# Layer 1's experts: VectorE makes the low part of the next turned rows between the second and the third instruction of the phases' wrap

## The chip, the core and the metric

The kernel runs on one core of a Trainium2 chip. The time is the device time of one execution in microseconds (us). The core has TensorE (PE; its weight loads are listed apart as PEld), VectorE (DVE), ScalarE (ACT), GpSimd (POOL) and SyncE (SP, which issues DMAs). Each engine works through its own list of instructions in order, and waits on semaphores that other engines raise.

## The reference, cut to what matters

The program has two layers, each with an attention half `s` and a mixture-of-experts half that gates it, `x = x + s * silu(ffn(norm(x)))`. Layer 0's attention is a gated linear recurrence, layer 1's is causal softmax attention with 16 heads. The part that the change touches is layer 1's mixture of experts:

```python
scores = jnp.einsum('btd,nd->btn', x, router_w) + router_bias
topv, topi = jax.lax.top_k(scores, TOPK)          # 2 of 16 experts
weights = jax.nn.softmax(topv, axis=-1)
mag = jnp.einsum('td,ndh->tnh', fx, bank_mag)
freq = jnp.einsum('td,ndh->tnh', fx, bank_freq)
hidden = jnp.tanh(mag) * jnp.cos(jax.nn.softplus(freq) + 0.1 + bank_phase[None, :, :])
out_all = jnp.einsum('tnh,nhd->tnd', hidden, bank_down)
...
out = out * jax.lax.rsqrt(jnp.mean(out * out, axis=-1, keepdims=True) + EPS) * norm_w
```

There are 4,096 tokens of 128 features, 16 experts with 256 hidden features each, and 2 experts for each token.

## The kernel before, in words

Tokens are sorted by expert into blocks of 128 rows, and four blocks make a group, so a tile is 128 x 512 or, for both halves of the hidden features, 128 x 1024. Layer 1 has 20 groups. A common walk (`walk`) is run once for each engine and calls that engine's own part of every step, so the order in which `walk` names the steps is the order of every engine's list. Nothing else sets the order.

In layer 1's loop over `g` in 0 to 20 (here called lap `g`) the steps are: `turn` of the next group `g + 1`; `ffn1` parts 0 and 1 of group `g`; a few fifths of the softmax attention (`mha`); `ffn1` part 2, which is the down product of group `g - 1`; more attention; and `wrap(g)`.

- `turn`: PE turns the rows of a group into a bank of PSUM (L609). ACT copies them to bf16, the high part (`hi`, L1062). DVE subtracts that from the bank and so makes the low part (`lo`, L1560), and raises `x_lo`. The bank is free after that, and the low part is read by the up products of the next lap.
- `ffn1` parts 0 and 1, on PE: for each expert block the up products in three bf16 passes (L654 to L656), into a bank for `mag` and a bank for `freq`. On ACT (`hidden1`): tanh of `mag` (L1092), |freq| (L1093). On DVE (`relu1`): max(freq, 0) (L1608). After the first half of this, ACT takes the sine of the group before (`sine1`, L1109); after the second half it loads another function table (L861) and makes the softplus in two passes (`softplus1`, L1100 and L1102).
- POOL adds the phases to the relu's output (L1893).
- `wrap`, on DVE: three instructions that bring the phase into one period for the sine. A scalar_tensor_tensor scales and adds (L1595), a tensor_scalar rounds by adding a large number (L1597), and a second scalar_tensor_tensor subtracts the rounded number (L1599). Each waits for the one before by the semaphore `f1_wrap`. The sine of the group waits for the third.
- POOL multiplies tanh by the sine (L1898), PE makes the down product (L684), ACT moves it out (L1128), and POOL scatters it to DRAM.
- The attention's steps on PE take their PSUM banks from the same ring of eight in turn: scores in one orientation (L736, L739), their maxima on DVE (L1701), scores in the other (L759 to L766), exponentials on ACT (L1199), and so on. A step that takes a bank waits until the last reader of that bank is done, so the scores L736 can wait for `lo`, and the scores L759 for `relu1`.

Of the kernel before, what the change touches and what calls it, by code (L numbers as in the profile page):

```python
# [10 lines left out]
ALU = mybir.AluOpType  # L11
# [6 lines left out]
INV2PI = 0.15915494309189535  # L18
MAGIC = 12582912.0
# [30 lines left out]
def pieces(g):  # L50

    return (slice(0, 1024),) if g < 19 else (slice(0, 512), slice(512, 1024))
# [6 lines left out]
def build(nc, A, out):  # L59
    with ExitStack() as ctx:  # L60
# [7 lines left out]
        def sig(name, per=1):  # L68
            return Sig(ctx.enter_context(nc.semaphore(name)), per)
# [73 lines left out]
        rbuf = [sb(1024) for _ in range(2)]  # L143
# [5 lines left out]
        ub = [xnf[:, 2048 + 1024 * i:3072 + 1024 * i] for i in range(2)]  # L149
# [100 lines left out]
        f1_act, f1_relu, f1_phase, f1_soft = sig("f1_act", 4), sig("f1_relu", 2), sig("f1_phase", 2), sig("f1_softplus", 2)  # L250
        f1_wrap, f1_sin, f1_h = sig("f1_wrap", 3), sig("f1_sin"), sig("f1_h")
# [38 lines left out]
        def walk(do):  # L290

            def mha(a, b):

                for i in range(a, b):
                    if i % 5 < 3:
                        do["mha1"](i // 5, i % 5)
                    else:
                        do["mha2"](i // 5, i % 5 - 3)
            do["setup"]()
            for g in range(NG + 5):  # L300
                do["norm"](0, g)
                if g == 4:
                    do["set_gates"]()
            for part in range(3):
                do["gla"](-1, part)
            do["silus"](0, 2)
            do["route"](0)
            do["silus"](2, NG)
            for part in range(3):
                do["gla"](0, part)  # L310
            for t in range(1, 7):
                for part in range(3):
                    do["scatter"](0, 3 * (t - 1) + part, 18)
                    if t == 1 and part == 0:
                        do["set_later"]()
                    do["gla"](t, part)
                for c in range(8 * (t - 1) // 6, 8 * t // 6):
                    do["w1"](c)
                if t == 1:
                    do["route_end"](0)  # L320
            do["begin"](0)
            do["turn"](0, 0)
            for g in range(19):
                t = TICKS[g]
                if g + 1 < 18:
                    do["turn"](0, g + 1)
                if t:
                    do["gla"](t, 0)
                do["ffn0"](g, 0)
                do["ffn0"](g, 1)  # L330
                if t:
                    do["gla"](t, 1)
                do["ffn0"](g, 2)
                if t:
                    do["gla"](t, 2)
            do["mha_begin"]()
            for g in range(NG + 5):
                do["join"](0, g)
                if g >= 2:
                    do["norm"](1, g - 2)  # L340
                if g >= 5:
                    mha(5 * (g - 5) // 2, 5 * (g - 4) // 2)
                if g >= 2:
                    do["norm_end"](g - 2)
            do["route"](1)
            do["route_end"](1)
            for t in range(7):
                for e in range(18 * t // 7, 18 * (t + 1) // 7):
                    do["scatter"](1, e, 18)
                    mha(20 + e, 21 + e)  # L350
                do["mf"](t)
            do["mf"](7)
            do["begin"](1)
            do["turn"](1, 0)
            done, left = 38, 41
            for g in range(21):
                if g + 1 < 20:
                    do["turn"](1, g + 1)
                do["ffn1"](g, 0)
                do["ffn1"](g, 1)  # L360
                n = -(-left // (19 - g)) if g < 19 else g - 19
# [15 lines left out]
        def _(eng):  # L377
# [470 lines left out]
            def nothing(*_):  # L848
# [1 line left out]

            walk({"setup": nothing, "set_gates": nothing, "set_later": nothing, "norm": norm, "norm_end": norm_end, "gla": gla, "route": route, "route_end": route_end, "silus": silus, "scatter": nothing, "w1": w1,
                  "turn": turn, "ffn0": ffn0, "mha_begin": all_banks, "join": nothing, "last_join": nothing, "mha1": mha1, "mha2": mha2,
                  "mf": nothing, "begin": nothing, "wrap": nothing, "ffn1": ffn1, "end": nothing})

        @block.scalar
        def _(eng):
# [389 lines left out]
            def nothing(*_):  # L1246
                pass

            walk({"setup": nothing, "set_gates": nothing, "set_later": nothing, "norm": norm, "norm_end": norm_end, "gla": gla, "route": route, "route_end": route_end, "silus": silus, "scatter": nothing, "w1": w1,
                  "turn": hi, "ffn0": ffn0, "mha_begin": nothing, "join": join, "last_join": last_join, "mha1": mha1, "mha2": mha2,  # L1250
                  "mf": mf, "begin": nothing, "wrap": nothing, "ffn1": ffn1, "end": nothing})

        @block.vector
        def _(eng):
            tt, ts, stt, cp = eng.tensor_tensor, eng.tensor_scalar, eng.scalar_tensor_tensor, eng.tensor_copy
# [326 lines left out]
            def ffn0(g, part):  # L1582
                if part < 2 and g < 18:
                    hidden0(g, part)
                if part == 2 and g >= 1:
                    biased0(g - 1)

            def wrap1(g):
                if g == 20:
                    return  # L1590
                for p, cs in enumerate(pieces(g)):
                    U, R = ub[g % 2][:, cs], rbuf[g % 2][:, cs]
                    eng.wait_ge(*f1_soft.at(g, 2 * p + 1))
                    eng.wait_ge(*f1_phase.at(g))
                    stt(R, U, INV2PI, R, ALU.mult, ALU.add).then_inc(f1_wrap.sem, 1)  # L1595
                    eng.wait_ge(*f1_wrap.at(g, 3 * p))
                    ts(U, R, MAGIC, None, ALU.add).then_inc(f1_wrap.sem, 1)  # L1597
                    eng.wait_ge(*f1_wrap.at(g, 3 * p + 1))
                    stt(U, U, MAGIC, R, ALU.subtract, ALU.subtract).then_inc(f1_wrap.sem, 1)  # L1599

            def relu1(g, p):
                R, cs = rbuf[g % 2], slice(512 * p, 512 * p + 512)
# [140 lines left out]
            def nothing(*_):  # L1743
# [1 line left out]

            walk({"setup": setup, "set_gates": set_gates, "set_later": set_later, "norm": norm, "norm_end": norm_end, "gla": gla, "route": route, "route_end": route_end, "silus": nothing, "scatter": nothing, "w1": w1,
                  "turn": lo, "ffn0": ffn0, "mha_begin": mha_begin, "join": join, "last_join": last_join, "mha1": mha1, "mha2": mha2,
                  "mf": mf, "begin": nothing, "wrap": wrap1, "ffn1": ffn1, "end": nothing})

        @block.gpsimd  # L1750
        def _(eng):
# [170 lines left out]
            def nothing(*_):  # L1922
# [1 line left out]

            walk({"setup": setup, "set_gates": nothing, "set_later": nothing, "norm": norm, "norm_end": nothing, "gla": gla, "route": route, "route_end": nothing, "silus": nothing, "scatter": scatter, "w1": nothing,
                  "turn": nothing, "ffn0": experts0, "mha_begin": nothing, "join": nothing, "last_join": last_join, "mha1": nothing, "mha2": nothing,
                  "mf": nothing, "begin": begin, "wrap": nothing, "ffn1": experts1, "end": nothing})

        @block.sync
        def _(eng):  # L1930
# [96 lines left out]
            def nothing(*_):  # L2027
# [1 line left out]

            walk({"setup": setup, "set_gates": nothing, "set_later": nothing, "norm": nothing, "norm_end": nothing, "gla": nothing, "route": route, "route_end": nothing, "silus": nothing, "scatter": nothing, "w1": nothing,  # L2030
                  "turn": nothing, "ffn0": experts0, "mha_begin": mha_begin, "join": join, "last_join": last_join, "mha1": nothing,
                  "mha2": nothing, "mf": mf, "begin": begin, "wrap": nothing, "ffn1": experts1, "end": end})


def _layout(v):
# [57 lines left out]
```

## Time and profile before

| what | us |
|---|---|
| median of 3 runs | 1055.73 |
| lowest and highest of them | 1053.32 and 1060.38 |
| the profiled execution's own time | 1056.45 |
| its span in the trace | 1054.6 |
| layer 1's expert loop, 676 to 1012 of the span | 336.0 |
| busy over the whole span: PE, DVE, ACT, POOL | 760.9, 638.3, 643.9, 448.6 |

The page gives shares over the span, while stages differ: the walk from 0 to 422 us is layer 0, then the join and the second norm to 554, the routing of layer 1 to 676, the expert loop that the change touches to 1012, and the last join. A row of a timeline has the start in us, the duration in us, the engine, the line of the kernel, the operation, its output and input shapes, and in brackets how long the engine was idle before it and which engine and line released it. Start plus duration is the end; the next instruction of an engine may start a little before that. A row of the chain of waits has the start, the duration, and the engine and line.

### The profile page before, as it was taken

What the parts mean: (1) busy time and instruction counts of PE and PEld (TensorE: products, weight loads), DVE (VectorE), ACT (ScalarE), POOL (GpSimd) and SP (SyncE); (2) the same over time, 40 slices, a digit from 0 to 9 for tenths busy, and PEclk for the clock granted to TensorE, in tenths of its full rate; (3) what the DMA queues carried; (4) which work ended last, traced back from release to release, by engine and by line L of the source; (5) the groups of instructions that cost most, each with busy time, mean ns of one, the idle gap of its engine ahead of it and who ended that gap; (6) DMA issues with size and microseconds to landing.
All of it is one profiled execution on the core that took longest, in us unless ns stands there. A gap on an engine that the chain in (4) does not pass through costs nothing.

```text
span 1054.6 us, 22559 instructions
## 1 busy us (share of the span) xinstructions
PE 760.9 (72%) x8773; PEld 590.4 (56%) x8780; DVE 638.3 (61%) x1142; ACT 643.9 (61%) x1227; POOL 448.6 (43%) x463
## 2 busy tenths in 40 slices
PE   3845766999989896078772687687778877888660
PEld 3534444788878886055551445456666766666540
DVE  7766433666766743776577545465566566566447
ACT  4445333786686654456441444575868878868766
POOL 3265555134434546100003666223556656546632
PEclk9967666999999999578695877688889999889875
DMA  9611111111111111600001522200111111110053
GB/s 314 258 39 55 52 41 38 42 32 44 44 38 47 41 47 37 185 1 1 1 2 42 179 77 67 79 12 21 32 36 37 32 41 36 29 37 27 19 150 110
DMA packets 62363, 63.87 MB, mean 61 GB/s; under 512 B 7378, under 2 KB 52322, under 8 KB 62132
## 3 DMA queue, kind: packets, MB, share of 16 engines
q1 hardware_dynamic: 53300, 43.99, 14.3%
q0 software_dynamic: 8960, 18.43, 5.4%
q8 instruction: 73, 1.20, 0.5%
q14 instruction: 30, 0.25, 0.1%
HBM read 31.84 MB, written 30.55 MB: 59 GB/s over the span
## 4 chain that ended last, share of the span: by engine, by line
PE 42%; ACT 22%; DVE 16%; issue 12%; another core or an unknown queue 4%; DMA 1%; POOL 1%; SPq 1%; ACTq 0%; DVEq 0%
ACT arena L1199 4%; PE bank L766 4%; PE bank L713 4%; PE bank L684 3%; ACT L861 3%; PE bank L668 3%; DVE arena L1476 3%; PE bank L778 2%; ACT arena L1109 2%; PE bank L759 2%; PE bank L401 2%; PE bank L481 2%; PE bank L654 2%; PE bank L739 2%
## 5 line engine op out<-in xcount | busy, mean ns | idle before, releaser
L1852 POOL DMA_INDIRECT ys<-arena x152 | 161.6, 1063 | 217.0 <-ACT arena L1128 68.4
L1833 POOL DMA_INDIRECT xs<-arena x128 | 126.7, 990 | 73.0 <-issue 33.0
L1199 ACT ACTIVATE arena<-bank 128x512 f32<-128x512 f32 x192 | 98.9, 600 | 90.8 <-PE bank L766 59.2
L1701 DVE TENSOR_REDUCE arena<-bank 128x2 bf16<-128x512 f32 (+1 forms) x192 | 119.1, 681 | 55.8 <-PE bank L739 50.5
L654 PE MATMUL bank<-arena 128*128 128x128 bf16 x608 | 106.7, 220 | 18.1 <-DVE arena L1506 11.0
L656 PE MATMUL bank<-arena 128*128 128x128 bf16 x608 | 106.6, 220 | 0.0
L655 PE MATMUL bank<-arena 128*128 128x128 bf16 x608 | 106.6, 220 | 0.0
L861 ACT ACT_TABLE_LOAD x72 | 92.4, 1283 | 1.3
L1689 DVE SCALAR_TENSOR_TENSOR arena<-arena,bank 128x512 bf16<-128x512 bf16 x64 | 46.2, 745 | 73.8 <-ACT arena L1172 70.4
L654 PEld LDWEIGHTS bank<-arena 128*128 x608 | 60.3, 99 | 23.8 <-issue 20.9
L713 PE MATMUL bank<-arena 128*128 128x256 f32 x256 | 66.6, 407 | 0.8 <-issue 0.8
L684 PE MATMUL bank<-arena 128*128 x320 | 52.0, 330 | 15.8 <-POOL arena L1898 13.7
L684 PEld LDWEIGHTS bank<-arena 128*128 128x128 f32 x320 | 50.8, 246 | 19.0 <-issue 18.3
L1790 POOL TENSOR_TENSOR arena<-arena 128x4 f32<-128x4 f32 x16 | 16.2, 1011 | 103.0 <-DVE arena L1300 85.0
L655 PEld LDWEIGHTS bank<-arena 128*128 x608 | 59.7, 98 | 0.3
L656 PEld LDWEIGHTS bank<-arena 128*128 x608 | 59.6, 98 | 0.1
L736 PE MATMUL bank<-arena 32*128 32x256 bf16 (+1 forms) x512 | 23.3, 278 | 47.1 <-DVE arena L1689 14.8
L1898 POOL TENSOR_TENSOR arena<-arena 128x1024 f32<-128x1024 f32 x19 | 44.5, 2344 | 29.0 <-ACT arena L1109 25.5
L713 PEld LDWEIGHTS bank<-arena 128*128 128x128 f32 x256 | 49.9, 205 | 8.9 <-issue 2.5
L481 PE MATMUL bank<-arena 128*128 128x256 bf16 x128 | 40.6, 317 | 13.4 <-issue 12.4
L766 PE MATMUL bank<-arena 128*128 128x256 bf16 (+1 forms) x192 | 48.3, 388 | 0.1
L1608 DVE TENSOR_SCALAR arena<-bank 128x512 f32<-128x512 f32 x40 | 27.6, 689 | 34.3 <-ACT arena L1093 32.9
(229 smaller groups left out, 2049.1 us busy)
## 6 DMA issues: line engine op xcount, KB each, us to landing
xs<-arena SPq DMA_DIRECT2D x19, 516.0 KB, 9.2
arena<-xs SPq DMA_DIRECT2D x38, 258.0 KB
arena<-ys SPq DMA_DIRECT2D x32, 256.0 KB, 5.1
arena<-in_MF SPq DMA_DIRECT2D x8, 512.0 KB
ys<-arena POOLq DMA_INDIRECT x152
arena<-in_x SPq DMA_DIRECT2D x8, 256.0 KB, 5.5
arena<-in_W SPq DMA_DIRECT2D x8, 256.0 KB
xs<-arena POOLq DMA_INDIRECT x128
```

Of the source, the lines that this page charges most:

```text
L481: mm(o, Wqk0[:, 0, c], X[:, 0, :], stop=False)
L654: mm(o, hi, b[:, 0, c4], stop=False)
L655: mm(o, hi, b[:, 1, c4], start=False, stop=False)
L656: i = mm(o, lo, b[:, 0, c4], start=False)
L684: i = mm(k[:, 128 * j:128 * j + 128], tb[g % 2][:, h0:h0 + 128], D, start=(c == 0), stop=(c == 1))
L713: j = mm(k[:, 256 * z:256 * z + 256], Wqk[:, c:c + 128], xnT[:, 256 * b:256 * b + 256])
L766: mm(kv_[:, :, 0:128], identb, bc(negtb, 1, [128, len(gs), 128]), start=False).then_inc(m_s2.sem, 1)
L861: eng.preload_act_table_set(name)
L1199: act(PT[kt_][:, i, gs[0]:gs[0] + len(gs), :], bank_of["s2", b, n, i][:, :].rearrange("p (g q) -> p g q", q=w), ACT.Exp, scale=8 ** -0.5). ...
L1701: red(negM[b % 2][:, u, 32 * i + gs[0]:32 * i + gs[0] + len(gs)], kv_, op=ALU.max, negate=True).then_inc(m_max.sem, 1)
L1833: eng.indirect_dma_start(xs[l][:, :], bass.IndirectOffsetOnAxis(ap=slot_i[l][:, m:m + 1], axis=0), xrow[:, t, :], None).then_inc(rows_move ...
L1852: eng.indirect_dma_start(ys[l][:, :], bass.IndirectOffsetOnAxis(ap=yid[g % 4][:, j:j + 1], axis=0), y[:, 128 * j:128 * j + 128], None).the ...
```

## The change

The walk gets a new step, `wrapped(g - 1)`, right behind `turn` of lap `g`. The first two instructions of the wrap of groups 0 to 18 stay where they were, at the end of their lap. The third is moved into the new step, in the next lap, behind that lap's `turn`. Group 19's wrap, in two halves, moves as a whole into lap 20's step. All other engines have nothing to do in the new step. No instruction is added, removed or changed, and no wait.

```diff
             for g in range(21):
                 if g + 1 < 20:
                     do["turn"](1, g + 1)
+                do["wrapped"](g - 1)
                 do["ffn1"](g, 0)
...
+            def wrap_rounded(g, p, cs):
+                U, R = ub[g % 2][:, cs], rbuf[g % 2][:, cs]
+                eng.wait_ge(*f1_soft.at(g, 2 * p + 1))
+                eng.wait_ge(*f1_phase.at(g))
+                stt(R, U, INV2PI, R, ALU.mult, ALU.add).then_inc(f1_wrap.sem, 1)
+                eng.wait_ge(*f1_wrap.at(g, 3 * p))
+                ts(U, R, MAGIC, None, ALU.add).then_inc(f1_wrap.sem, 1)
+
+            def wrap_rest(g, p, cs):
+                U, R = ub[g % 2][:, cs], rbuf[g % 2][:, cs]
+                eng.wait_ge(*f1_wrap.at(g, 3 * p + 1))
+                stt(U, U, MAGIC, R, ALU.subtract, ALU.subtract).then_inc(f1_wrap.sem, 1)
+
             def wrap1(g):
-                if g == 20:
-                    return
-                for p, cs in enumerate(pieces(g)):
...
+                if g < 19:
+                    wrap_rounded(g, 0, pieces(g)[0])
+
+            def wrapped1(g):
+                if 0 <= g < 19:
+                    wrap_rest(g, 0, pieces(g)[0])
+                elif g == 19:
+                    for p, cs in enumerate(pieces(g)):
+                        wrap_rounded(g, p, cs)
+                        wrap_rest(g, p, cs)
```

The first place is VectorE's list from the end of lap 6 into lap 7. Before, `lo` of group 8 (L1560) stands behind all three instructions of wrap 6:

```order
L1722 TENSOR_TENSOR arena<-bank,arena 128x128 [waits m_y]
L1595 SCALAR_TENSOR_TENSOR arena<-arena 128x1024 [waits f1_phase,f1_softplus]
L1597 TENSOR_SCALAR arena<-arena 128x1024 [waits f1_wrap]
L1599 SCALAR_TENSOR_TENSOR arena<-arena 128x1024 [waits f1_wrap]
L1560 SCALAR_TENSOR_TENSOR arena<-bank,arena 128x512 [waits x_hi1]
L1608 TENSOR_SCALAR arena<-bank 128x512 [waits f1_wrap,f1_act]
L1608 TENSOR_SCALAR arena<-bank 128x512 [waits f1_act]
```

In the same place of VectorE's list in the changed kernel, the wrap is L1593, L1595 and L1600, `lo` is L1561 and the relu is L1621:

```order
L1735 TENSOR_TENSOR arena<-bank,arena 128x128 [waits m_y]
L1593 SCALAR_TENSOR_TENSOR arena<-arena 128x1024 [waits f1_phase,f1_softplus]
L1595 TENSOR_SCALAR arena<-arena 128x1024 [waits f1_wrap]
L1561 SCALAR_TENSOR_TENSOR arena<-bank,arena 128x512 [waits x_hi1]
L1600 SCALAR_TENSOR_TENSOR arena<-arena 128x1024 [waits f1_wrap]
L1621 TENSOR_SCALAR arena<-bank 128x512 [waits f1_wrap,f1_act]
L1621 TENSOR_SCALAR arena<-bank 128x512 [waits f1_act]
```

`lo` and the wrap's third instruction have changed places; nothing else has moved. This exchange stands 18 times in the list, for the wraps of groups 0 to 17.

The second place is VectorE's list in the last two laps, where there is no group left to turn. In the changed kernel wraps 18 and 19 stand there as they did before:

```order
L1593 SCALAR_TENSOR_TENSOR arena<-arena 128x1024 [waits f1_phase,f1_softplus]
L1595 TENSOR_SCALAR arena<-arena 128x1024 [waits f1_wrap]
L1600 SCALAR_TENSOR_TENSOR arena<-arena 128x1024 [waits f1_wrap]
L1621 TENSOR_SCALAR arena<-bank 128x512 [waits f1_wrap,f1_act]
L1621 TENSOR_SCALAR arena<-bank 128x512 [waits f1_act]
L1593 SCALAR_TENSOR_TENSOR arena<-arena 128x512 [waits f1_phase,f1_softplus]
L1595 TENSOR_SCALAR arena<-arena 128x512 [waits f1_wrap]
L1600 SCALAR_TENSOR_TENSOR arena<-arena 128x512 [waits f1_wrap]
```

Here the order is the old one: the wrap's three instructions follow one another, since no `lo` is there to go between them.

## Rows read from the trace of the kernel before

**Rows 1.** The page's chain that ended last, by engine, over the whole span.
```profile
PE 42%; ACT 22%; DVE 16%; issue 12%; another core or an unknown queue 4%; DMA 1%; POOL 1%; SPq 1%; ACTq 0%; DVEq 0%
```

**Rows 2.** Busy us by engine (PE, PEld, DVE, ACT, POOL), PEclk, DMA, of the loop.
```profile
676.00:1012.00 336.00, 264.43 (x3229) 209.93 (x3228) 199.53 (x300) 261.08 (x402) 171.74 (x156) 0.89 0.11 31
```

**Rows 3.** The chain of waits, part of laps 1 to 3: start, duration, engine, line.
```profile
720.00 1.24 DVE arena L1599
721.26 1.06 ACT arena L1109
...
727.93 0.75 DVE arena L1689
...
757.49 1.23 DVE arena L1595
```

**Rows 4.** Waits from 676 to 1012: us in total, times, the longest.
```profile
PE bank L759 <- DVE arena L1608: 17.3, 9, 2.4
PE bank L736 <- DVE arena L1560: 14.0, 11, 2.2
...
ACT arena L1109 <- DVE arena L1599: 5.7, 8, 1.3
```

**Rows 5.** Timeline of VectorE from wrap 1 into lap 2.
```profile
719.27 0.69 DVE L1597 TENSOR_SCALAR arena<-arena 128x1024 f32<-128x1024 f32 x1
720.00 1.23 DVE L1599 SCALAR_TENSOR_TENSOR arena<-arena 128x1024 f32<-128x1024 f32 x1
721.14 0.69 DVE L1560 SCALAR_TENSOR_TENSOR arena<-bank,arena 128x512 bf16<-128x512 f32 x1
721.74 0.68 DVE L1608 TENSOR_SCALAR arena<-bank 128x512 f32<-128x512 f32 x1
```

**Rows 6.** Timeline of ScalarE: sines of groups 1, 6 and 18.
```profile
721.26 1.06 ACT L1109 ACTIVATE arena<-arena 128x1024 f32<-128x1024 f32 x1 [0.29 <-DVE arena L1599]
...
807.84 1.06 ACT L1109 ACTIVATE arena<-arena 128x1024 f32<-128x1024 f32 x1 [1.08 <-DVE arena L1599]
...
995.06 1.06 ACT L1109 ACTIVATE arena<-arena 128x1024 f32<-128x1024 f32 x1 [1.26 <-DVE arena L1599]
```

**Rows 7.** Timeline of VectorE: the end of wrap 4.
```profile
773.62 0.69 DVE L1597 TENSOR_SCALAR arena<-arena 128x1024 f32<-128x1024 f32 x1
774.35 1.24 DVE L1599 SCALAR_TENSOR_TENSOR arena<-arena 128x1024 f32<-128x1024 f32 x1
```

**Rows 8.** Timeline of ScalarE: `hi` of group 6 and the sine of group 4.
```profile
773.04 0.64 ACT L1062 ACTIVATE arena<-bank 128x512 bf16<-128x512 f32 x1
...
775.97 1.06 ACT L1109 ACTIVATE arena<-arena 128x1024 f32<-128x1024 f32 x1
```

**Rows 9.** Timeline of ScalarE: `hi` of group 12 and the sine of group 10.
```profile
867.81 0.63 ACT L1062 ACTIVATE arena<-bank 128x512 bf16<-128x512 f32 x1
...
870.72 1.06 ACT L1109 ACTIVATE arena<-arena 128x1024 f32<-128x1024 f32 x1
```

**Rows 10.** Timeline of VectorE: wrap 10's second instruction and `lo` of group 12.
```profile
866.30 0.69 DVE L1597 TENSOR_SCALAR arena<-arena 128x1024 f32<-128x1024 f32 x1
...
868.47 0.69 DVE L1560 SCALAR_TENSOR_TENSOR arena<-bank,arena 128x512 bf16<-128x512 f32 x1 [0.22 <-ACT arena L1062]
```

**Rows 11.** Timeline of TensorE: scores of lap 5, down products of laps 10 and 15.
```profile
776.34 0.40 PE L736 MATMUL bank<-arena 32*128 32x256 bf16 x8 [0.94 <-DVE arena L1560]
...
778.87 0.62 PE L759 MATMUL bank<-arena 32*128 32x256 bf16 x8 [1.59 <-DVE arena L1608]
...
859.87 2.20 PE L684 MATMUL bank<-arena 128*128 x16
...
938.46 3.62 PE L684 MATMUL bank<-arena 128*128 x16
```

**Rows 12.** Half-microsecond windows in laps 10 and 15, columns as in rows 2.
```profile
860.50:861.00 0.50, 0.50 (x6) 0.50 (x6) 0.00 (x0) 0.50 (x2) 0.00 (x0) 1.00 0.00 0
...
939.00:939.50 0.50, 0.50 (x4) 0.50 (x4) 0.00 (x0) 0.50 (x2) 0.00 (x0) 0.50 0.07 21
```

More of the change, by code:

```diff
@@ L852, in _ @@
                   "turn": turn, "ffn0": ffn0, "mha_begin": all_banks, "join": nothing, "last_join": nothing, "mha1": mha1, "mha2": mha2,
-                  "mf": nothing, "begin": nothing, "wrap": nothing, "ffn1": ffn1, "end": nothing})
+                  "mf": nothing, "begin": nothing, "wrap": nothing, "wrapped": nothing, "ffn1": ffn1, "end": nothing})
         @block.scalar
@@ L1250, in _ @@
                   "turn": hi, "ffn0": ffn0, "mha_begin": nothing, "join": join, "last_join": last_join, "mha1": mha1, "mha2": mha2,
-                  "mf": mf, "begin": nothing, "wrap": nothing, "ffn1": ffn1, "end": nothing})
+                  "mf": mf, "begin": nothing, "wrap": nothing, "wrapped": nothing, "ffn1": ffn1, "end": nothing})
         @block.vector
@@ L1586, in ffn0 @@
                     biased0(g - 1)
-            def wrap1(g):
-                if g == 20:
-                    return
-                for p, cs in enumerate(pieces(g)):
[L1592 to L1599, printed above, removed]
+            def wrap_rounded(g, p, cs):
[9 more added lines that the diff above has]
+                stt(U, U, MAGIC, R, ALU.subtract, ALU.subtract).then_inc(f1_wrap.sem, 1)
+            def wrap1(g):
+                if g < 19:
[7 more added lines that the diff above has]
+                        wrap_rest(g, p, cs)
             def relu1(g, p):
@@ L1747, in _ @@
                   "turn": lo, "ffn0": ffn0, "mha_begin": mha_begin, "join": join, "last_join": last_join, "mha1": mha1, "mha2": mha2,
-                  "mf": mf, "begin": nothing, "wrap": wrap1, "ffn1": ffn1, "end": nothing})
+                  "mf": mf, "begin": nothing, "wrap": wrap1, "wrapped": wrapped1, "ffn1": ffn1, "end": nothing})
         @block.gpsimd
@@ L1926, in _ @@
                   "turn": nothing, "ffn0": experts0, "mha_begin": nothing, "join": nothing, "last_join": last_join, "mha1": nothing, "mha2": nothing,
-                  "mf": nothing, "begin": begin, "wrap": nothing, "ffn1": experts1, "end": nothing})
+                  "mf": nothing, "begin": begin, "wrap": nothing, "wrapped": nothing, "ffn1": experts1, "end": nothing})
         @block.sync
@@ L2031, in _ @@
                   "turn": nothing, "ffn0": experts0, "mha_begin": mha_begin, "join": join, "last_join": last_join, "mha1": nothing,
-                  "mha2": nothing, "mf": mf, "begin": begin, "wrap": nothing, "ffn1": experts1, "end": end})
+                  "mha2": nothing, "mf": mf, "begin": begin, "wrap": nothing, "wrapped": nothing, "ffn1": experts1, "end": end})
 def _layout(v):
```

## The prediction

> **What bounds the kernel now.** I read the page's chain first. By engine it has no single owner: TensorE holds 42% of it, ScalarE 22%, VectorE 16% [rows 1]. So the stage decides, and I cut the trace there. The change touches the loop over layer 1's experts alone, 336.0 us long, where TensorE is busy for 264.43 us and ScalarE for 261.08, VectorE for only 199.53 [rows 2]. No engine is full; what counts is who waits for whom in a lap.
>
> The chain of waits inside the loop says that. In lap 2 it goes through the third instruction of the wrap (L1599 at 720.00), straight into the sine (L1109 at 721.26), on through ScalarE's tanh, table load and softplus, to VectorE's split of the attention's heads (L1689 at 727.93), through TensorE, and so to the next place where a wrap is on it (757.49) [rows 3]. The reader should see that the sine follows the wrap after 0.03 us: 720.00 + 1.23 = 721.23, and it starts at 721.26 [rows 5, 6]. In those laps every delay of the third instruction is a delay of the chain.
>
> The list of waits tells how often. ScalarE waits for L1599 in 8 places, 5.7 us in all [rows 4]. Four of these are 0.29 long (groups 1, 3, 8, 13), three are 1.08 (groups 6, 11, 16), and one, group 18, is 1.26 [rows 6]. In the other laps the sine comes later than the wrap, since ScalarE is still at work. The same list has what the change is good for: TensorE's scores L736 wait 11 times for `lo`, 14.0 us in all [rows 4].
>
> **The change, step by step.** Nothing is added or removed, and 18 times `lo` and the wrap's third instruction change places. I follow both.
>
> The spacing comes from one stretch of VectorE. An instruction that waits for the one before starts 0.73 us after it (719.27 to 720.00, the first lasting 0.69). One that does not starts 0.60 after an instruction of the same length (721.14 to 721.74) [rows 5]. So after the change `lo` starts 0.60 behind L1597 and the third instruction 0.60 behind `lo`: 1.20 in place of 0.73, a slip of 0.47 us. `lo` itself came 1.87 behind L1597 (719.27 to 721.14) and now comes 0.60 behind it, 1.27 earlier. The relu behind both comes 0.13 earlier (1.87 + 0.60 = 2.47 before, 1.20 + 1.14 = 2.34 now). VectorE gains 0.13 in each of the 18 laps, 2.3 us in all; I count that at nothing, because the relu's release is not on the chain in the laps where VectorE is behind, and where ScalarE is behind the relu waits for ScalarE anyway.
>
> On the slip the Trainium skill can be set against the row. The page "VectorE: DVE Perf Modes", section "The DRAIN you can't avoid", says that a semaphore between two Vector instructions costs nothing extra, as the next one waits for the pipe to empty either way. By that rule there would be no gap to fill, the slip would be the whole 0.69 of `lo`, and the seven laps below would give 4.8 us; the trace does not agree here, 0.73 against 0.60, and the sum goes by the row.
>
> *Seven laps where the sine waits for the wrap* (groups 1, 3, 6, 8, 11, 13, 16). `hi` was done long before there, so `lo` waits for nothing, and the sine slips by 0.47: 7 x 0.47 = 3.3 us, all on the chain. The eighth, group 18, has no `lo` to let pass; it and both halves of group 19 keep their order and cost nothing.
>
> *Three laps where the slip just reaches the sine* (groups 4, 9, 14). For group 4: L1597 at 773.62, `lo` at 774.22, the third at 774.82, which ends at 776.06 with its 1.24; 0.03 later the sine could start, at 776.09, and it started at 775.97 [rows 7, 8]. That is 0.12; by the same working the two others give 0.10 each. Together 0.3 us.
>
> *Eight laps where `lo` must wait for `hi`* (groups 0, 2, 5, 7, 10, 12, 15, 17). Here the change adds a real wait ahead of the third instruction and the two relus queued behind it. Group 10 is the latest: `hi` ends at 868.44, `lo` starts 0.03 later at 868.47, as it does now, while L1597 began at 866.30 [rows 9, 10]. The third instruction then runs from 869.07 to 870.30 and the sine, which starts at 870.72, has 0.39 to spare [rows 9]. The reason holds in every lap: ScalarE itself has the table load, a tanh and an |freq| between `hi` and the sine, longer than `lo` and the third together. Cost nothing; without that cover it would be what the third instruction is late by.
>
> *What the earlier `lo` frees.* Of the 14.0 us that L736 waits, three waits of about 2.2 (groups 6, 11, 16) would lose 1.27 each, and the eight others, 0.9 on average, would vanish: 14.0 - 3 x (2.2 - 1.27) = 11 us. I count it at nothing. What stands behind L736 on TensorE is the scores L759, and they wait for a bank that `relu1` frees, 17.3 us over nine times [rows 4]; in lap 5 for 1.59 us, right behind the scores that waited 0.94 for `lo` [rows 11]. That relu waits for |freq|, which stands behind the sine on ScalarE. TensorE gets to the same door sooner. The maxima on VectorE stand behind the same relu.
>
> No DMA moves, and none of SyncE's or GpSimd's queue is passed. GpSimd's product and the down product follow the sine and slip with it, beside the chain.
>
> The sum is 3.3 + 0.3 = 3.6 us. Its bounds: 0 if nothing comes through, and 7 x 0.69 + 0.3 = 5.1 if nothing of `lo` overlaps its neighbours. I take 3.6, since rows 5 show the overlap directly. Against the profiled execution's own time this gives 1056.45 + 3.6 = 1060.1; that execution stands 0.7 above the median of the runs, so the median should be 1059.4 us, 0.3% above 1055.73.
>
> **The rivals.**
>
> *The slip is absorbed.* Some later wait of a lap takes up the 0.47. Against it, the chain is followed from sine to next wrap without a break [rows 3]; for it, a chain names one release at each step, and others may end close by. Time: about 1056 at the median. Chance 0.12.
>
> *TensorE's freed time decides.* If the scores L759 were held by L736 and not by the relu's bank, 11 us would come back: 1060.1 - 11 = 1049, 1048.4 at the median, faster by 0.7%. It decides only where the wait for the relu is shorter than the 0.94 that falls away; it is 1.59 in lap 5 [rows 11]. Chance 0.05.
>
> *The clock takes more.* The scores L736 now run right behind the up products, so the two holes in TensorE's work, 0.94 before them and 1.59 behind them in lap 5 [rows 11], become one of about 2.5. In some laps the granted clock falls to half after these holes: the same sixteen instructions of the down product took 2.20 us in lap 10, with the clock back at 1.00 during them, and 3.62 in lap 15 with the clock at 0.50, 1.42 more [rows 11, 12]. If one long hole brings the low clock earlier or keeps it longer in four of the eight laps with such a hole (half of them, my choice), that is 5.7 us: 1065.8, 1065.1 at the median, slower by 0.9%. It decides from one lap on where the down product, which stands on the chain, moves from 2.2 to 3.6. Chance 0.10.
>
> *The clock gives back.* The same price the other way, since lap 15 shows room to gain: 1060.1 - 5.7 = 1054.4, 1053.7 at the median. For it, up products and scores now form one piece of work. The Trainium skill, "Perfetto Trace Analysis", section "Matmul Optimizations", says that TensorE scales with its use and that matmuls should therefore run back to back in batches; what rows 12 show, a clock of 0.50 behind the holes and 1.00 later, fits that. Chance 0.10.
>
> **How the numbers follow.** My forecast has 0.60; the remaining 0.03 is for what I have not thought of. Its own range is 1056.5 to 1062: the bounds of the slip, and about a microsecond for the spread of the runs. The two clock cases lie at both ends, so the range is 1053.5 to 1065.2. It leaves out the case of the freed TensorE, half of each clock case's far side and the rest, under 0.2. A measurement of this kernel can tell about 1% from no change. Under 1045.2 lies only what goes beyond the freed TensorE: 0.03. Above 1066.3 lies the clock case with five or more laps: 0.06. Within 1%: 0.91.
>
> **What would show it.** ScalarE's wait for the wrap's third instruction should grow from 5.7 us in 8 places to about 9.3 in 11. The scores' wait for `lo` should fall from 14.0 to about 3, and the wait of L759 for the relu should grow by most of what falls away. The third instruction should start 1.20 behind the second in the seven laps, and the loop should take about 339.6 us in place of 336.0. The prediction is wrong if the loop is not longer although the sine waits longer (absorbed), if L759 starts earlier against the relu (TensorE decides), or if the down products' durations explain the difference (the clock).

## The result, and the profile after

The changed kernel took 1064.71 us (median of 39 executions) where the kernel before took 1056.66 (39 executions on the same chip). The ratio is 1.0068, with a 95% interval of 1.0052 to 1.0085, so it is slower by 7.2 us (5.5 to 9.0); the two medians lie 8.05 apart, and what follows goes by the ratio. The forecast was slower by 3.6 us. The direction held, the size is off by a factor of two. The profiled execution of the changed kernel took 1061.89 us, with a span of 1060.0.

The page's chain by engine hardly moves against [rows 1]:

```profile
PE 43%; ACT 20%; DVE 17%; issue 12%; another core or an unknown queue 3%; DMA 1%; POOL 1%; SPq 1%; ACTq 0%; DVEq 0%
```

The loop has the same window as in [rows 2] (columns as there), and the granted clock, third from the right, reads 0.87 where it read 0.89:

```profile
676.00:1012.00 336.00, 264.24 (x3180) 213.77 (x3181) 195.42 (x297) 255.45 (x392) 168.74 (x152) 0.87 0.10 29
```

How long the loop takes is read from one landmark to the next: the first instruction of wrap 1 and that of wrap 18, on VectorE's timeline. Between these two lies every place for which the forecast had a cost. Before (L1595):

```profile
718.02 1.22 DVE L1595 SCALAR_TENSOR_TENSOR arena<-arena 128x1024 f32<-128x1024 f32 x1
...
991.83 1.22 DVE L1595 SCALAR_TENSOR_TENSOR arena<-arena 128x1024 f32<-128x1024 f32 x1
```

After (the same instruction is L1593 there):

```profile
716.43 1.22 DVE L1593 SCALAR_TENSOR_TENSOR arena<-arena 128x1024 f32<-128x1024 f32 x1
...
997.02 1.22 DVE L1593 SCALAR_TENSOR_TENSOR arena<-arena 128x1024 f32<-128x1024 f32 x1
```

That is 273.81 us before and 280.59 after, 6.8 more (7.1 from wrap 0 to wrap 18). So the loss of these two executions lies inside the loop.

The slip itself came as forecast. VectorE's timeline from wrap 1 into lap 2, which answers to [rows 5]:

```profile
717.68 0.69 DVE L1595 TENSOR_SCALAR arena<-arena 128x1024 f32<-128x1024 f32 x1
718.29 0.68 DVE L1561 SCALAR_TENSOR_TENSOR arena<-bank,arena 128x512 bf16<-128x512 f32 x1
718.89 1.21 DVE L1600 SCALAR_TENSOR_TENSOR arena<-arena 128x1024 f32<-128x1024 f32 x1
720.02 0.68 DVE L1621 TENSOR_SCALAR arena<-bank 128x512 f32<-128x512 f32 x1
```

The third instruction (now L1600) starts 1.21 behind the second, where it was 0.73. The sines on ScalarE (now L1110), the first two of [rows 6]:

```profile
720.13 1.06 ACT L1110 ACTIVATE arena<-arena 128x1024 f32<-128x1024 f32 x1 [0.76 <-DVE arena L1600]
...
804.56 1.06 ACT L1110 ACTIVATE arena<-arena 128x1024 f32<-128x1024 f32 x1 [1.55 <-DVE arena L1600]
```

They wait 0.76 and 1.55 where they waited 0.29 and 1.08, each 0.47 longer. The chain of waits still goes through that place, from the wrap into the sine (compare [rows 3]):

```profile
718.37 0.07 DVE arena L1561
718.44 0.45 issue
718.89 1.23 DVE arena L1600
720.13 1.06 ACT arena L1110
```

The list of waits from 676 to 1012 (us in total, times, the longest), which answers to [rows 4]:

```profile
PE bank L760 <- DVE arena L1621: 33.4, 11, 3.4
...
ACT arena L1110 <- DVE arena L1600: 9.0, 8, 1.6
...
DVE arena L1561 <- ACT arena L1063: 6.6, 9, 1.5
...
PE bank L737 <- DVE arena L1561: 3.8, 5, 1.0
```

TensorE's scores (now L737) wait 3.8 us for `lo` in place of 14.0, and the second scores (now L760) wait 33.4 for the relu in place of 17.3. `lo` now waits for `hi`, 6.6 us. The sine's waits grew by 3.3 us, from 5.7 to 9.0. That leaves some 3.5 us of the loss which the sine's waits do not show.

TensorE shows what else differs. Some of its holes (stretches without work) are longer. The down product of lap 4 (L684 before, L685 after) waits for GpSimd's product, which follows the sine. Before:

```profile
764.44 2.02 PE L684 MATMUL bank<-arena 128*128 x16 [1.71 <-POOL arena L1898]
```

After:

```profile
761.79 2.02 PE L685 MATMUL bank<-arena 128*128 x16 [2.15 <-POOL arena L1911]
...
765.63 0.41 PE L737 MATMUL bank<-arena 32*128 32x128 bf16 x16 [1.81 <-DVE arena L1702]
```

The hole is 0.44 longer, a second hole of 1.81 follows (in both kernels), and then the two part: the granted clock of the work behind it is 0.58 on average in the changed kernel, where it was 1.00. After, then before, in windows at the same place of the lap:

```profile
766.50:769.50 3.00, 3.00 (x27) 1.85 (x26) 2.18 (x4) 1.17 (x3) 0.96 (x1) 0.58 0.17 49
```

```profile
768.00:771.00 3.00, 2.72 (x42) 1.41 (x42) 2.07 (x7) 0.15 (x1) 1.93 (x2) 1.00 0.13 44
```

In laps 9 and 14 the clock falls too where it was 1.00 before, there within the down product itself (0.50 from 842.5 to 845.0 and from 924.5 to 927.0). These laps are not themselves where the time goes: from wrap 3 to wrap 4 it is 0.48 more, the slip, and from 8 to 9 and 13 to 14 it is 0.47 and 0.29 less, since the hole of 1.81 behind the slower down product shrinks (in lap 9 to 0.28). Summed over half-microsecond windows from 690 to 1010, TensorE stands at 1.2 GHz for 71.1 us before and 78.5 after, each in one profiled execution. All down products together say it too (count, busy us, mean ns, from 676 to 1012; ten of the changed kernel's matmuls come behind that, and with them it is 57.7 us), before and after:

```profile
L684 PE MATMUL bank<-arena 128*128 x320 | 52.0, 330 | 15.8 <-POOL arena L1898 13.7 <-DVE arena L1615 2.1
```

```profile
L685 PE MATMUL bank<-arena 128*128 x310 | 56.1, 357 | 17.0 <-POOL arena L1911 15.1 <-DVE arena L1628 1.9
```

And over the executions of the changed kernel, from 1056.61 to 1071.56 us, time and mean granted clock (0.827 to 0.852) go together: 5.8 us for each 0.01 of clock, with a correlation of -0.86. That does not say which of the two follows the other, and in the kernel before the same correlation is weak (-0.26 over the 34 executions beside `gated7`, -0.37 over the 28 beside `fill_before`).

So the theory to test was: **the slip costs its 3.3 us directly, and about as much again since TensorE's holes grow and the clock falls behind them.** Its rivals: the earlier scores do it, by making one long hole of two; or the wait for `hi` does it; or a slipped lap simply costs twice its slip, whatever the clock.

### The profile page after: what moved, and what is told of

The parts are those of the page before. It is cut to its first block, busy times and chain, and to the rows that moved or that the text cites. A ratio compares the mean times of both kernels' runs of the same rounds, so it can differ in the third digit from the quotient of the medians.

```text
span 1060.0 us, 22559 instructions
## 1 busy us (share of the span) xinstructions
PE 762.6 (72%) x8773; PEld 595.6 (56%) x8780; DVE 637.2 (60%) x1142; ACT 644.5 (61%) x1227; POOL 450.0 (42%) x463
## 4 chain that ended last, share of the span: by engine, by line
PE 43%; ACT 20%; DVE 17%; issue 12%; another core or an unknown queue 3%; DMA 1%; POOL 1%; SPq 1%; ACTq 0%; DVEq 0%
PE bank L767 4%; PE bank L685 4%; PE bank L714 4%; ACT arena L1200 4%; ACT L862 3%; PE bank L669 3%; DVE arena L1477 3%; PE bank L779 2%; ACT arena L1110 2%; PE bank L760 2%; PE bank L655 2%; PE bank L657 2%; PE bank L740 2%; PE bank L402 2%
## 5 line engine op out<-in xcount | busy, mean ns | idle before, releaser
L1846 POOL DMA_INDIRECT xs<-arena x128 | 127.1, 993 | 73.3 <-issue 33.4
L685 PE MATMUL bank<-arena 128*128 x320 | 57.7, 356 | 17.0 <-POOL arena L1911 15.1
L685 PEld LDWEIGHTS bank<-arena 128*128 128x128 f32 x320 | 56.4, 270 | 20.4 <-issue 19.9
L714 PEld LDWEIGHTS bank<-arena 128*128 128x128 f32 x256 | 50.0, 206 | 9.0 <-issue 2.5
L760 PE MATMUL bank<-arena 32*128 32x128 bf16 (+1 forms) x512 | 23.7, 292 | 39.9 <-DVE arena L1621 33.4
L1621 DVE TENSOR_SCALAR arena<-bank 128x512 f32<-128x512 f32 x40 | 27.6, 690 | 36.6 <-ACT arena L1094 34.3
```

The costliest lines, as they stand in the source:

```text
L685: i = mm(k[:, 128 * j:128 * j + 128], tb[g % 2][:, h0:h0 + 128], D, start=(c == 0), stop=(c == 1))
L714: j = mm(k[:, 256 * z:256 * z + 256], Wqk[:, c:c + 128], xnT[:, 256 * b:256 * b + 256])
L1846: eng.indirect_dma_start(xs[l][:, :], bass.IndirectOffsetOnAxis(ap=slot_i[l][:, m:m + 1], axis=0), xrow[:, t, :], None).then_inc(rows_move ...
```

## The experiments

Ratios are to the kernel before on the same chip, from five rounds each, with their 95% intervals. The 1.0068 of the full change was not measured again beside them, so the pairs on one chip weigh more than a comparison with it.

### Which laps carry the loss

`gated7` makes the exchange in the seven laps alone whose sine waits for the wrap, `free11` in the eleven others.

```diff
+            early = (1, 3, 6, 8, 11, 13, 16)
...
                 if g < 19:
                     wrap_rounded(g, 0, pieces(g)[0])
+                    if g not in early:
+                        wrap_rest(g, 0, pieces(g)[0])
...
             def wrapped1(g):
                 if 0 <= g < 19:
-                    wrap_rest(g, 0, pieces(g)[0])
+                    if g in early:
+                        wrap_rest(g, 0, pieces(g)[0])
```

(`free11` has the other eleven numbers in `early`.)

> Lo and the wrap's third instruction change places only in the seven groups where the sine waited for the wrap (1, 3, 6, 8, 11, 13, 16). Before's median is 1056.7 us over 39 runs, the full change's 1064.7 (ratio 1.0068, so about 7.2 us). Theory slip (all of the loss comes from the sine's 0.47 us in seven laps, passed on enlarged): about +7 us, ratio 1.0065. Theory holes (3.3 us of slip, the rest from the scores L736 that start at once and leave one long hole, at a lower clock): 3.3 us of slip and at most the three laps 6, 11, 16 of the holes, ratio 1.003 to 1.005. Theory wait (VectorE's new wait for hi in eight other laps costs the rest): 3.3 us, ratio 1.003.

> The exchange only in the eleven other groups (0, 2, 4, 5, 7, 9, 10, 12, 14, 15, 17), where the sine did not wait for the wrap; by the rows the sine slips there by 0.3 us in all. Theory slip: ratio 1.000, no loss. Theory holes: the eight laps where L736 no longer waits 0.9 us for lo keep their long hole, about +3.5 us, ratio 1.002 to 1.004, and a lower granted clock than before. Theory wait: about +3.5 us too, but at the clock of before.

Measured: `gated7` 1.0039 (1.0007 to 1.0072), `free11` 1.0022 (0.9992 to 1.0052). The two add up to 1.0061, near the 1.0068 of the whole. Taken alone, 1.0039 lies nearer to what the rivals expected (1.003 to 1.005) than to the theory's 1.0065, which the interval leaves open. In `gated7` the sine's waits are those of the full change:

```profile
PE bank L760 <- DVE arena L1626: 28.1, 11, 3.0
...
PE bank L685 <- POOL arena L1916: 15.1, 7, 4.8
...
PE bank L737 <- DVE arena L1561: 10.3, 11, 1.0
...
ACT arena L1110 <- DVE arena L1600: 9.0, 8, 1.6
```

The seven laps alone cost something, and the down product's wait for GpSimd is 15.1 as in the full change; the eleven others cost nothing that can be told from zero, though up to 0.005 stays possible: the loop in the profiled execution of `free11` is 3.6 us longer from wrap 1 to wrap 18 (277.40), 1.62 of it from wrap 9 to wrap 10, where two holes have become one of 2.71. And the intervals are wide: the executions of `gated7` lie in two heaps, three from 1046.6 to 1049.0 us at a mean clock of 0.846 to 0.848, and nine from 1055.4 to 1062.0 at 0.833 to 0.845. The pair points at the seven laps and does not prove them.

### Is it the one long hole?

`hold` is the full change, but TensorE's scores wait in eleven laps for the wrap's third instruction, so that they start late again and the hole is divided.

```diff
                 do["wrapped"](g - 1)
+                do["hold"](g - 1)
...
+            def hold(g):
+                if g in (0, 2, 4, 6, 7, 9, 11, 12, 14, 16, 17):
+                    eng.wait_ge(*f1_wrap.at(g, 2))
```

> The full change, and TensorE waits in the eleven laps where L736 waited for lo (groups 0, 2, 4, 6, 7, 9, 11, 12, 14, 16, 17) until the wrap's third instruction is done, so that the scores start about when they did before and the hole is divided again. Theory slip and theory wait: as the full change, ratio 1.0065 to 1.007. Theory holes: only the slip stays, +3.6 us, ratio 1.0034, with the granted clock of before (0.838 to 0.84) in place of a lower one.

Measured: 1.0084 (1.0057 to 1.0111). The waits show that the hole is divided, 13.1 us in front of the first scores and 21.2 in front of the second (14.0 and 17.3 before):

```profile
PE bank L765 <- DVE arena L1626: 21.2, 11, 2.3
...
PE bank L742 <- DVE arena L1605: 13.1, 11, 1.9
```

Nothing came back, and the mean clock was the lowest of all, 0.831. If the one long hole were the cause, 1.0034 was expected, and the interval excludes that. The holes are not quite those of before (in lap 10 they are 1.20 and 2.33, where they were 0.94 and 1.61), so a small share of the long hole is not excluded.

### Does the loss go when the sine no longer waits for the wrap?

`sine_late` is the kernel before with the sine behind the second half's tanh and |freq| in all laps. `sine_mixed` does so only in laps 2, 4, 7, 9, 12, 14, 17 and 19, where the sine waited. `sine_mixed_after` is the changed kernel with the move of `sine_mixed`.

```diff
-                if part == 0 and g >= 1:
+                late = g in (2, 4, 7, 9, 12, 14, 17, 19)
+                if part == (1 if late else 0) and g >= 1:
```

(`sine_late` has `part == 1` there.)

> The kernel before, but ScalarE takes the sine of the last group behind the second half's tanh and |freq| instead of ahead of them. The 1.0 us of these two covers most of the eight waits for the wrap (5.7 us), and the second relu, which the scores L759 wait for (17.3 us), comes about 1 us earlier; against that the product on GpSimd and the down product get the sine up to 1 us later (13.7 us of waits of L684 for the product). If the wait for the wrap and the relu's bank are what bounds a lap, faster by 5 to 15 us, ratio 0.986 to 0.995. If the down product bounds it, 0 to +7 us, ratio 1.000 to 1.007.

> The kernel before, with the sine behind the second half's tanh and |freq| only in the eight laps where it waited for the wrap (2, 4, 7, 9, 12, 14, 17, 19); elsewhere it stays where it was. The eight waits, 5.7 us, should nearly vanish (0.29 to nothing, 1.08 to 0.12), and nothing is later in the other laps, so faster by 3 to 6 us, ratio 0.994 to 0.997, if these waits are on the chain. If what is behind the sine (product, down product) bounds these laps, no gain, 0.999 to 1.002.

> The changed kernel with the same move of the sine in the same eight laps. The slip of 0.47 us is then covered by ScalarE's own work in four of the seven laps (0.76 against 0.96) and in part in three (1.55 against 0.96). Theory slip, with or without the clock: against the kernel before with the same move only about 1.4 + 0.3 = 1.7 us are left, a difference of 0.0016 in the ratio. Theory wait or theory holes (VectorE's waits for hi, the scores that start early): the difference stays between 0.003 and 0.007.

Measured: `sine_late` 0.9987 (0.9965 to 1.0009), `sine_mixed` 1.0001 (0.9978 to 1.0024), `sine_mixed_after` 1.0013 (0.9989 to 1.0037). In `sine_late` the product becomes late instead, and the down product waits 24.2 us for it in place of 13.7:

```profile
PE bank L684 <- POOL arena L1898: 24.2, 13, 5.0
```

In `sine_mixed_after` the sine's waits for the wrap are almost gone, while `lo` waits for `hi` and the second scores for the relu about as long as in the changed kernel (6.6 and 33.4):

```profile
PE bank L760 <- DVE arena L1622: 29.5, 11, 3.4
...
DVE arena L1562 <- ACT arena L1063: 7.5, 10, 1.5
...
ACT arena L1110 <- DVE arena L1601: 1.7, 3, 0.6
```

Against `sine_mixed`, the whole change costs 0.0012 here (plus or minus some 0.0033) instead of 0.0068; about 0.0016 was expected, since in groups 6, 11 and 16 the sine still slips (it starts 3.70 behind the wrap's first instruction, against 3.24 in `sine_mixed`). So most of the loss comes in through the sine, and the earlier scores and the wait for `hi`, which are all still there, carry at most a part of it.

`sine_mixed` itself gained nothing, although all 5.7 us of the sine's waits went. The move does not bring the sine forward, however: in groups 1, 3, 8 and 13 it starts later. In group 3 it starts 3.87 behind the wrap's first instruction, where it was 3.23 (757.49 to 760.72):

```profile
756.07 1.22 DVE L1596 SCALAR_TENSOR_TENSOR arena<-arena 128x1024 f32<-128x1024 f32 x1
...
759.94 1.06 ACT L1109 ACTIVATE arena<-arena 128x1024 f32<-128x1024 f32 x1
```

In groups 6, 11 and 16 it starts where it did, 3.24 behind, and only what stands behind it on ScalarE comes earlier. And in laps 4, 9 and 14 the hole before the down product is 2.32 to 2.34 us long, where it was 1.71. So there are two readings of the missing gain: the later sine ate it, or a clock that takes back what is given. The second called for kernels in which the clock has nothing to take.

### The clock held up: filled holes

The filler is matmuls into a bank that TensorE has just taken, whose results the step that owns the bank overwrites. In `fill_before` and `fill_after` both kernels got one table of counts.

```diff
+            def fill(k, n):
+                for _ in range(n):
+                    mm(k[:, :], identb, selb.rearrange("p g k -> p (g k)"))
...
+                    fill(k, {3: 6, 8: 6, 13: 6, 5: 4, 10: 4, 15: 4}.get(g, 0))
...
+                if n == 0 and lap[0] in (2, 4, 9, 14):
+                    fill(four[0][1], 18 if lap[0] == 2 else 6)
...
+                    if i == 0 and lap[0] in (1, 3, 5, 8, 10, 13, 15, 18) and not lap[1]:
+                        lap[1] = True
+                        fill(four[0][1], 7)
```

> The kernel before, with matmuls whose results are overwritten put into TensorE's holes of the loop: 7 (128x512) ahead of the scores L759 in the eight laps where they wait for the relu, 6 ahead of the down product in laps 4, 9, 14 and 4 in laps 6, 11, 16, 18 or 6 ahead of the split heads' scores in laps 2, 4, 9, 14. They only fill waiting time if the clock is full. Theory clock (a longer sine wait makes TensorE's holes longer and costs a second time through the granted clock): the loop's clock rises from 0.90 towards 1.0 and the down products go from 3.6 to 2.2 us, so faster than before by 5 to 10 us, ratio 0.990 to 0.995. Theory slip enlarged without the clock: the clock rises too, but the time stays or grows a little, ratio 0.998 to 1.003.

> The changed kernel with the same filling matmuls. Theory clock: only the slip of 3.6 us is left against the filled kernel before, so a difference of 0.0034 in the ratio between the two. Theory slip enlarged: the difference between the two stays 7 us, 0.0068.

Measured: `fill_before` 0.9873 (0.9841 to 0.9905), `fill_after` 0.9954 (0.9935 to 0.9973). Work that nobody needs made both faster. The difference between them stayed at 0.0081, against the theory as it stood. But the table was cut for the holes of the kernel before; in the changed one a hole of 2.55 us was left open in laps 7, 12 and 17, and the mean clocks were 0.865 and 0.861. In the profiled executions the two kernels differ by 0.50, 0.49 and 0.48 from wraps 3, 8 and 13 to the next, where the clock is full in both, and by 2.53 and 2.73 from wraps 11 and 16 to the next (laps 12 and 17), where it falls in the changed kernel alone. From wrap 6 to wrap 7, where it falls in both and stays down longer in the kernel before, the changed one is 0.80 shorter. As a whole the pair is inconclusive, and the reason for the next three.

`fill2_before` and `fill2_after` have a table each, as far as their own holes have room. `fill2_sine` is `fill2_before` with the move of `sine_mixed`, and without the two filler matmuls in each of laps 7 and 12.

```diff
+            scores1 = {2: 18, 4: 6, 9: 6, 14: 6, 7: 9, 12: 9, 17: 9, 1: 3, 3: 3, 5: 3, 8: 3, 10: 3, 13: 3, 15: 3, 18: 3}
+            scores2 = {1: 9, 3: 10, 5: 6, 8: 10, 10: 6, 13: 11, 15: 6, 18: 11, 7: 2, 12: 2}
+            products = {3: 6, 8: 6, 13: 6, 5: 4, 10: 4, 15: 4}
```

and in `fill2_after`

```diff
+            scores1 = {2: 20, 4: 6, 9: 6, 14: 6, 7: 3, 12: 3, 17: 3}
+            scores2 = {1: 13, 3: 13, 5: 12, 8: 13, 10: 12, 13: 13, 15: 12, 18: 13, 7: 10, 12: 10, 17: 10}
+            products = {3: 8, 8: 8, 13: 8, 5: 4, 10: 4, 15: 4}
```

> The kernel before, with filler matmuls (their results are overwritten by the step that owns the bank) in TensorE's holes of the expert loop, in each hole as many as it has room for, set right behind the taking of the first of four banks. Theory A (the sine's slip is worth its 3.3 to 3.6 us on the chain, and the rest of the loss is TensorE's clock, which falls in the holes that the slip makes longer): at least as fast as the first filled kernel, a ratio of about 0.985 to the kernel before, with a granted clock of 0.865 or more over the span. Theory B (the slip costs about twice its size with no help of the clock): the same, this kernel is their common base.

> The changed kernel with filler matmuls (overwritten, as in the other one) in its own holes, which are fewer and longer, so that they are filled as far as those of the filled kernel before. Theory A: with the clock high in both, the difference to the filled kernel before is the slip alone, 3.3 to 3.6 us, or 0.0031 to 0.0034 in the ratio (about 0.988 against 0.985). Theory B: the difference stays at 7 us, 0.0066 to 0.008. In the profile, the sine's waits for the wrap stay at about 9 us in 8 places under both.

> The filled kernel before, with the sine behind the second half's tanh and |freq| in laps 2, 4, 7, 9, 12, 14, 17 and 19, where it waited for the wrap. Without filler this move was worth nothing (1.0001), though the 5.7 us of waits vanished. Theory A: the clock had taken back what the move gave; with the holes filled it gives 2 to 4 us, a ratio 0.002 to 0.004 below the filled kernel before. Theory B (the sine's wait itself is worth little, something else that follows the wrap decides): no difference to the filled kernel before, within 0.002.

Measured: `fill2_before` 0.9854 (0.9835 to 0.9872), `fill2_after` 0.9868 (0.9851 to 0.9885), `fill2_sine` 0.9823 (0.9803 to 0.9842). The windows from 690 to 980 (columns as in [rows 2]) of the kernel before, `fill2_before` and `fill2_after`:

```profile
690.00:980.00 290.00, 231.40 (x2851) 182.07 (x2849) 180.00 (x271) 227.89 (x352) 149.47 (x136) 0.90 0.11 31
```

```profile
690.00:980.00 290.00, 258.94 (x3161) 193.29 (x3178) 183.34 (x272) 237.08 (x368) 166.72 (x145) 0.99 0.11 33
```

```profile
690.00:980.00 290.00, 263.12 (x3159) 194.17 (x3177) 181.50 (x275) 234.14 (x364) 161.16 (x142) 0.99 0.11 32
```

Both filled loops now have the clock at 0.99, and the sine's waits are about what they were without filler (5.8 us in `fill2_before`), here in `fill2_after`:

```profile
ACT arena L1131 <- DVE arena L1621: 9.1, 8, 1.6
```

So this is the pair that has the slip and not the clock. The first instructions of wraps 1, 6, 7 and 18 in `fill2_before`:

```profile
715.98 1.21 DVE L1616 SCALAR_TENSOR_TENSOR arena<-arena 128x1024 f32<-128x1024 f32 x1
...
795.94 1.22 DVE L1616 SCALAR_TENSOR_TENSOR arena<-arena 128x1024 f32<-128x1024 f32 x1
...
808.84 1.22 DVE L1616 SCALAR_TENSOR_TENSOR arena<-arena 128x1024 f32<-128x1024 f32 x1
...
975.16 1.22 DVE L1616 SCALAR_TENSOR_TENSOR arena<-arena 128x1024 f32<-128x1024 f32 x1
```

and in `fill2_after`:

```profile
719.31 1.22 DVE L1614 SCALAR_TENSOR_TENSOR arena<-arena 128x1024 f32<-128x1024 f32 x1
...
800.34 1.22 DVE L1614 SCALAR_TENSOR_TENSOR arena<-arena 128x1024 f32<-128x1024 f32 x1
...
813.71 1.22 DVE L1614 SCALAR_TENSOR_TENSOR arena<-arena 128x1024 f32<-128x1024 f32 x1
...
982.18 1.22 DVE L1614 SCALAR_TENSOR_TENSOR arena<-arena 128x1024 f32<-128x1024 f32 x1
```

From wrap 6 to wrap 7 it is 12.90 against 13.37: 0.47, the slip and nothing else. All seven such laps differ by 0.47 to 0.49, 3.32 in sum, those from wraps 4, 9 and 14 to the next by 0.09, 0.09 and 0.08, and the rest by 0.05 at most. From wrap 1 to wrap 18 it is 259.18 against 262.87, 3.7 us more (3.3 from wrap 0, since the lap before gave 0.4 back); without filler it was 6.8. (Ahead of wrap 0, which the change does not touch, these two executions differ by as much again: 691.98 and 695.75.) In the time of the whole kernel the pair differs by 0.0014, about 1.5 us, which the two intervals leave open up to some 0.004; 0.0068 lies outside. The rival that a slipped lap costs twice its slip whatever the clock has fallen. What the pair does not separate is the clock from the holes themselves, since the filler changes both.

`fill2_sine` points the same way: 0.0031 below `fill2_before` (plus or minus some 0.0027), 3.3 us, for the move that without filler gave nothing. In its profiled execution the loop is 3.2 us shorter from wrap 1 to wrap 18 (256.00), 0.93, 0.91 and 0.92 of it from wraps 6, 11 and 16 to the next; in three of the four laps where the sine comes later the move gives nothing here either. The gains with filler and without, 0.0031 and -0.0001, differ by no more than their intervals, so that the clock took the gain back is likely and not shown. It is the fastest kernel of this study, 1.8% below the kernel before.

## Why the prediction was right or wrong

**The stage and the chain.** Right. The loss lies in the loop, and the chain still passes from the wrap into the sine.

**The slip of 0.47.** Right: 1.21 between second and third instruction (1.20 forecast), and 0.47 longer waits of the sine. The rule set against the row, from the Trainium skill's "VectorE: DVE Perf Modes", section "The DRAIN you can't avoid", would have given 0.69 for each; the trace does not agree with it after the change either, since the instructions that do not wait start 0.60 to 0.61 apart. The same section also says that a next instruction which is not held starts earlier, and that is what the trace shows.

**The seven laps, 3.3 us.** This is the term that was mis-sized. The sine's waits grew by exactly 3.3 us, and at full clock the seven laps cost 3.32. In the kernel as it is, where the clock is not full, the loop lost 6.8 to 7.1 us, about twice as much. The step assumed that what comes behind a delay takes as long as it did, while TensorE stood at 1.2 GHz for 78.5 us where it was 71.1. The prediction had a clock case, for 5.7 us at a chance of 0.10, but tied it to the scores: two holes that become one. `hold` divides that hole again and keeps the loss. The holes that the slip itself makes longer, such as the one before the down product in lap 4, were not in any of the cases. The prediction's own sign of the clock case showed, too: the down products' busy time rose from 52.0 to 57.7 us.

The forecast of 1059.4 us and its own range, 1056.5 to 1062, missed the measured 1064.71. The outer range, up to 1065.2, holds it by the upper clock case alone, whose amount fits while its road, the one long hole, does not: that is luck.

**The three near laps, 0.3 us.** Nearly right. The sine's waits stayed at 8 places, not 11. In lap 5 (group 4) the second instruction came 0.45 behind `hi` (770.97 and 770.52) where it came 0.58 behind it [rows 7, 8], and the third ended at 773.39, 0.06 ahead of the sine at 773.45. With filler the slip does reach the sine, for 0.08 to 0.09 a lap where 0.10 to 0.12 was forecast.

**The eight laps in which `lo` waits for `hi`, nothing.** Right. Group 10's `lo` starts at 869.10 after `hi` ends at 869.07, the third instruction ends at 870.93, and the sine starts at 871.35, 0.42 later; less the 0.03 between a wrap and its sine, 0.39 is to spare, as forecast. `sine_mixed_after` has 7.5 us of these waits and, beside its own base, no loss that stands clear of its interval.

**The 11 us of the earlier scores, nothing.** Right in what it came to: the wait for `lo` lost 10.2 us, and the wait of the second scores for the relu gained 16.1, where most of what falls away was forecast. TensorE comes to the same door sooner, and the door opens later. In lap 5 the scores L760 start after one hole:

```profile
776.35 0.40 PE L760 MATMUL bank<-arena 32*128 32x256 bf16 x8 [2.44 <-DVE arena L1621]
```

That is 0.94 + 1.59 of [rows 11] in one piece. The rival in which this time decides has fallen.

**Absorbed, and the clock that gives back.** Both fell. The slip reached the sine in every lap in which it waited, and with filler the next wrap as well; the clock went down, not up.

**What stays open.** Which of TensorE's holes make the clock fall, and how that turns into lost time, is not settled. Without filler the seven laps with the slip differ from wrap to wrap by -0.47 to 1.30, 3.28 in sum, and the other 3.5 us lie in the laps between them, from -1.94 to 2.47. The 2.47 stands from wrap 9 to wrap 10, where the kernel before had the low clock for half as long as the changed one; `sine_mixed` is 2.73 longer in the same lap, without the slip and at no loss in all. The time at 1.2 GHz in single profiles (85.3 us in `gated7`, 81.2 in `free11`, 92.2 in `hold`, 78.5 in `sine_mixed`) does not follow the times of these kernels. That the excess goes when the holes are filled and the clock stands at 0.99 is shown; that each lengthened hole takes its own share is only argued.

## What to carry to other kernels

Moving an independent instruction between two dependent ones is not free for whoever waits on the second: it costs the spacing, here 0.47 us for an instruction of 0.69, and that can be read from the trace to a hundredth. Where TensorE's granted clock is below full in the stage, a delay on the chain can be worth more than its length (here about twice), so weigh it with the clock's row in view. When a wait is taken away, look whether the waiting instruction really starts earlier. If the holes cannot be removed, fill them first, and then judge the other changes.

## What the runs showed of the hardware

Overwritten matmuls made the kernel faster. In `fill2_before` the filler (L397) added 42.2 us of work to TensorE, and the down products (L693) fell from a mean of 330 ns to 296:

```profile
L693 PE MATMUL bank<-arena 128*128 x320 | 44.1, 296 | 8.1 <-POOL arena L1919 5.8 <-DVE arena L1636 2.3
...
L397 PE MATMUL bank<-arena 128*128 128x512 bf16 x172 | 42.2, 379 | 1.3 <-issue 0.5
```

The whole kernel took 1.5% less, with a mean granted clock of 0.872 over its span where the kernel before had 0.838. The Trainium skill's "Perfetto Trace Analysis", section "Matmul Optimizations", asks for matmuls back to back; here the trace agrees, 0.90 against 0.99 from 690 to 980, even where the matmuls in between compute nothing.

Short holes did it, too, but their length alone does not decide. In lap 4 the clock stayed at 2.4 GHz after holes of 1.71 and 1.81 us in the kernel before, and in the changed one it fell to 1.2 GHz after holes of 2.15 and 1.81. In lap 14 it stayed at 2.4 GHz after 1.71 and 1.81, and fell within the down product behind a hole of 2.17, at 924.0. Yet in lap 14 of `free11` it fell after the same 1.71 and 1.81, and in lap 9 of `sine_mixed` it stayed at 2.4 GHz after 2.32 and 0.84.
